# Attention and gated MLP on 8 cores: order and halves in the last two tiles

## The chip, the cores and the metric

The kernel runs as one program on the 8 cores of one Trainium2 chip. Its time is the device time of the slowest core in microseconds; smaller is better. The cores do not exchange data: each computes its own 2048 rows of the result.

## The reference

For `x` of shape (2, 8192, 1024) in float32, without biases or scales in the norm:

```python
xn = layernorm(x)                                   # over the last axis
q, k, v = xn @ Wq, xn @ Wk, xn @ Wv                 # 1024 x 1024 each
s = softmax(causal(q @ k.T) / sqrt(1024)) @ v       # one head of width 1024
gate, up = xn @ (w_gate / 127).T, xn @ (w_up / 127).T     # hidden 3072
g = silu((silu(gate) * up) @ (w_down / 127).T)
out = x + s * g
```

## The kernel before

Each core has one of the two batches and every fourth row of it, as 16 tiles of 128 query rows (`NT`), and keys in blocks of 512 rows. The first part of the program, some 616 us, normalizes all rows, computes the gated MLP for the core's own rows, stores `g`, and forms the queries already multiplied by `Wq @ Wk.T`, so that normalized rows serve as keys. The values are normalized rows too: `Wv` is applied once per tile at its end.

The attention part is a list of 72 units. A unit is one query tile against one pair of key blocks. For unit n, TensorE computes the scores (`scores`, L976), VectorE the row maximum, ScalarE the exponentials, a DMA transpose on SP's queue turns them, and three units later (`LAG`) TensorE multiplies them by the values (`values`, L993) and VectorE adds the result up (`accumulate`, L665), for the last unit of a tile into a bf16 buffer `yb`. A value product waits until VectorE has read the one before it, as all of them share one PSUM set.

A tile then ends in these steps. `yb` is transposed to `yT`: by a DMA for the first 14 tiles that end, and by TensorE for the last two, with `transpose_result` (eight transposes, L1005) and a copy out of PSUM by ScalarE (`empty_result`, L819). `project` multiplies `yT` by `Wv` (16 matmuls of 512 columns, L1020). VectorE finishes the tile (`finish`): a multiply with 1/l and `g` (L681) and an add of the residual `x` (L685). ScalarE's queue issues the store of 128 x 1024 float32 (`store_out`, L738).

The order in which tiles end is `FIN`; its last three are tile 13, tile 15 and tile 14 (places 13, 14 and 15, called `f` in the code). The last two units are (7, 15), with two key blocks, and (7, 14), with one, thus eight matmuls in its value product.

Every engine's order is written out ahead. For TensorE it is `attention_order`. Its last entries, with the steps as the lists name them, are:

```
value product of unit 70 (tile 15), projection 13,
value product of unit 71 (tile 14), transposes 15,
transposes 14, projection 15,
projection 14
```

The same list without the value products deals out three PSUM slots in turn (`SCORE_RING`, `SLOT`); `ring_free` makes the user of a slot wait for the one three entries earlier to be read. VectorE's order is a loop over the same steps: maximum, `accumulate`, `finish`. So the `finish` of tile 13 stands ahead of the `accumulate` of unit 71, on which the transposes of tile 14 wait. ScalarE's loop has the exponentials, `empty_result`, loads and, one step after a projection, `store_out`. The semaphores that the change touches are `s_vo` (projection done), `s_fo` (multiply done), `s_ad` (add done) and `s_out` (store landed).

Of the kernel before, what the change touches and what calls it, by code (L numbers as in the profile page):

```python
# [11 lines left out]
ALU = mybir.AluOpType  # L12
# [4 lines left out]
NT = 16  # L17
QR = NT * 128
DC = DM // 128
# [87 lines left out]
def tiles_of(sb):  # L107
    tiles = list(range(2 * sb, NT))
    return tiles if sb < 7 else tiles[::-1]
# [3 lines left out]
NU = len(UNITS)  # L113
UNIT = {u: n for n, u in enumerate(UNITS)}
LAST_UNIT = {sb: max(UNIT[(sb, t)] for t in tiles_of(sb)) for sb in range(8)}
FIN = [t for sb in range(8) for t in tiles_of(sb) if t // 2 == sb]
PLACE = {t: f for f, t in enumerate(FIN)}
NKB = 6
LAG = 3
# [9 lines left out]
def units_of_tile(t):  # L129
    return [UNIT[(sb, t)] for sb in range(t // 2 + 1)]  # L130
# [4 lines left out]
TAKE = {UNIT[(t // 2, t)] + LAG + (11 if t < 2 else 1): t for t in range(NT)}  # L135
PROJ = {n + (2 if t < 14 else 1): t for n, t in TAKE.items()}
# [48 lines left out]
def attention_order():  # L185


    order = []
    for n in range(STEPS):
        if n < NU:  # L190
            order.append(("qk", n))
        if 0 <= n - LAG < NU:
            order.append(("av", n - LAG))
        if n in TAKE and TAKE[n] >= 14:
            order.append(("yt", TAKE[n]))
        if n in PROJ:
            order.append(("vo", PROJ[n]))
    return order


# [6 lines left out]
def build():  # L207
# [13 lines left out]
    out_h = nc.dram_tensor("out", [QR, DM], F32, kind="ExternalOutput").ap()  # L221
# [11 lines left out]
    def at(name, shape, dtype, off):  # L233
        return nc.alloc_sbuf_tensor_at(name, shape, dtype, offset=BASE + off)
# [30 lines left out]
    linv = at("linv", [128, NT], F32, R + 29760)  # L265
# [8 lines left out]
    wv = at("wv_b", [128, DC, DM], BF16, 155648)  # L274
# [4 lines left out]
    yT = at("yT", [128, 2, DC, 128], BF16, R + 8192)  # L279
# [14 lines left out]
    def slot_of(w, cols):  # L294

        if SLOT[w] == 2:
            return pst[:, 0:cols]
        return ps[:, SLOT[w] * 1024:SLOT[w] * 1024 + cols]

    def trans_of(w):  # L300

        if SLOT[w] == 2:
            return tr[:, 0:1024]
        return psb[:, SLOT[w] * 2048:SLOT[w] * 2048 + 1024]

    def rest_of(f):

        if f >= 14:
            return xres2[:, f - 14, :], gres2[:, f - 14, :]
        return xres[:, f % 2, :], gres[:, f % 2, :]  # L310

    def sum_of(t):


        return oacc[:, t - 2 if t >= 2 else 12 + t, :]

    with contextlib.ExitStack() as es:
        def sem(name):
            return es.enter_context(nc.semaphore(name))
# [32 lines left out]
        s_rl = [sem("s_rl%d" % k) for k in range(4)]  # L352
        s_out = [sem("s_out%d" % k) for k in range(2)]
# [13 lines left out]
        s_vo = sem("s_vo")  # L367
        s_li = sem("s_li")
        s_fo = sem("s_fo")
        s_ad = sem("s_ad")  # L370
# [178 lines left out]
        def vector_prog(v):  # L549
# [31 lines left out]
            for w in NORM_ORDER:  # L581
# [8 lines left out]
                n = STEP[w]  # L590
# [14 lines left out]
                else:  # L605
                    c, t0 = w[1] // 2, 8 * (w[1] % 2) + 4
# [62 lines left out]
            def finish(t):  # L669
                f = PLACE[t]  # L670
                n = units_of_tile(t)[-1]
                v.wait_ge(s_l, n + 1)
                v.reciprocal(linv[:, t:t + 1], ls[:, n:n + 1]).then_inc(s_li, 1)
                v.wait_ge(s_li, f + 1)
                v.wait_ge(s_vo, f + 1)
                xr, gr = rest_of(f)
                if f >= 14:
                    v.wait_ge(s_rl[f - 12], 32)
                else:
                    v.wait_ge(s_rl[f % 2], 32 * (f // 2 + 1))  # L680
                v.scalar_tensor_tensor(out=sum_of(t), in0=slot_of(("vo", t), 1024),  # L681
                                       scalar=linv[:, t:t + 1], in1=gr,
                                       op0=ALU.mult, op1=ALU.mult).then_inc(s_fo, 1)
                v.wait_ge(s_fo, f + 1)
                v.tensor_add(sum_of(t), sum_of(t), xr).then_inc(s_ad, 1)  # L685
# [14 lines left out]
        def scalar_prog(a):  # L700
# [32 lines left out]
            def store_out(f):  # L733
                t = FIN[f]
                a.wait_ge(s_ad, f + 1)
                if f >= 2:
                    a.wait_ge(s_out[f % 2], 16 * (f // 2))
                a.dma_start(out=out_h[t * 128:(t + 1) * 128, :],  # L738
                            in_=sum_of(t)).then_inc(s_out[f % 2], 16)

# [7 lines left out]
            for w in ORDER:  # L748
                if w[0] == "x":
# [3 lines left out]
                    if x < 16:  # L753
                        a.wait_ge(s_tt, x + 1)
                        a.activation(out=xnq[:, x, :, :].rearrange("p c q -> p (c q)"),  # L755
                                     in_=tr[:, (x % 2) * 1024:(x % 2 + 1) * 1024],
# [6 lines left out]
                n = STEP[w]  # L763
# [14 lines left out]
                elif w[0] == "q":  # L778
                    c, t0 = w[1] // 2, 8 * (w[1] % 2)
                    a.wait_ge(s_sg, n + 1)  # L780
                    a.activation(out=qst[:, t0:t0 + 4, c, :],
                                 in_=ps[:, lo:lo + 512].rearrange("p (t q) -> p t q", q=128),
                                 func=AF.Copy).then_inc(s_sa, 1)
                else:
                    t = w[1]
# [39 lines left out]
            for n in range(STEPS):  # L825
# [17 lines left out]
                if n - 1 in PROJ:  # L843
                    f = PLACE[PROJ[n - 1]]
# [7 lines left out]
                for b, jj in VALUE_PARTS.get(n - LAG - 1, ()):  # L852
                    load_values(b, jj)
            for k in range(2):
                a.wait_ge(s_out[k], 16 * NT // 2)


        def tensor_prog(t):
# [93 lines left out]
            def ring_free(w):  # L952

                if w not in BEFORE:
                    if SLOT[w] < 2:
                        t.wait_ge(s_sa, NSTEP - 2 + SLOT[w])
                    return
                kind, k = BEFORE[w]
                if kind == "qk":
                    t.wait_ge(s_ex, k + 1)  # L960
                elif kind == "vo":
                    t.wait_ge(s_fo, PLACE[k] + 1)
                else:
                    t.wait_ge(s_ye, PLACE[k] - 13)
# [35 lines left out]
            def transpose_result(tile):  # L1000
                ring_free(("yt", tile))
                t.wait_ge(s_y, units_of_tile(tile)[-1] + 1)
                dst = trans_of(("yt", tile))
                for c in range(DC):
                    ins = t.transpose(dst[:, c * 128:(c + 1) * 128],  # L1005
                                      yb[:, PLACE[tile] % 2, c * 128:(c + 1) * 128], ident[:])
                ins.then_inc(s_yp, 1)

            def project(tile):
                f = PLACE[tile]  # L1010
                ring_free(("vo", tile))
                pr = slot_of(("vo", tile), 1024)
                if f >= 14:
                    t.wait_ge(s_ye, f - 13)
                else:
                    t.wait_ge(s_yt[f % 2], 16 * (f // 2 + 1))
                t.wait_ge(s_wv, 16 * DC)
                for c in range(DC):
                    for hf in range(2):
                        ins = t.matmul(pr[:, hf * 512:(hf + 1) * 512],  # L1020
                                       yT[:, f % 2, c, :], wv[:, c, hf * 512:(hf + 1) * 512],
                                       start=(c == 0), stop=(c == DC - 1))
                ins.then_inc(s_vo, 1)

            for kind, k in ATT:
                if kind == "qk":
                    scores(k)
                elif kind == "av":
                    values(k)
                elif kind == "yt":  # L1030
                    transpose_result(k)
                else:
                    project(k)

# [84 lines left out]
```

## Time and profile before

| what | value |
|---|---|
| time, median of 3 runs | 1160.03 us (1158.0, 1160.03, 1262.4) |
| the profiled execution | 1157.84 us |
| span of its slowest core (core 5) | 1156.3 us |
| spans of all cores | 1153.8 to 1156.3 us |
| TensorE matmul busy | 1121.3 us, 97% |
| VectorE, ScalarE, GpSimd busy | 477.6, 209.7, 92.6 us |

The span runs from the first to the last instruction of a core; the execution's own time has 1.5 us around it. TensorE is busy in almost all of the span, so a row of idle time on it is worth reading. Busy time does not show the clock: the profile lists the granted clock as a share of 2.4 GHz, and a matmul at 0.50 takes twice as long while it counts as busy all the same. Matmuls are pipelined, so that neighbours overlap in the rows: the step from one to the next is less than the duration of one.

### The profile page before, as it was taken

The numbers are of one execution on the slowest core, as the hardware profiler recorded it, in microseconds if no ns is written. First come the engines' busy times: TensorE is split into PE (matmuls) and PEld (weight loads), VectorE is DVE, ScalarE is ACT, GpSimd is POOL, SyncE is SP. The second block draws the span as 40 slices with busy tenths as digits, with TensorE's granted clock in tenths as the row PEclk, the third lists the DMA queues.
The fourth block names the chain that finished last, engine by engine and source line by source line (L and its number), as shares of the span: only waits on it lengthen the run. The fifth ranks groups of instructions, "written<-read, shape, count | busy, mean of one in ns | idle before, by whom it ended". The sixth has DMA issues, their size and how long they took to land.

```text
span 1156.3 us, 16781 instructions; the slowest of 8 cores (1153.8 to 1156.3 us)
## 1 busy us (share of the span) xinstructions
PE 1121.3 (97%) x5264; PEld 510.6 (44%) x5264; DVE 477.6 (41%) x728; ACT 209.7 (18%) x364; POOL 92.6 (8%) x159
## 2 busy tenths in 40 slices
PE   4899999999999999999999999999999999999997
PEld 2444444444444444444444444444444444444443
DVE  5643444444442123023213344544445445445554
ACT  3521111111111111011102111111121121212110
POOL 2321211111210001012100000000000000000000
PEclk9999999999999999999999999999999999999999
DMA  9879983329332762995216689769466676767771
GB/s 286 255 201 190 200 236 101 96 81 268 75 73 47 119 118 69 179 198 171 94 64 141 110 167 191 160 130 191 96 115 163 113 140 164 137 150 169 180 159 73
DMA packets 199830, 169.70 MB, mean 147 GB/s; under 512 B 159488, under 2 KB 159488, under 8 KB 198016
## 3 DMA queue, kind: packets, MB, share of 16 engines
q1 hardware_dynamic: 176480, 101.51, 37.7%
q10 hardware_dynamic: 19584, 44.05, 14.4%
q0 software_dynamic: 3680, 23.07, 13.0%
q8 instruction: 45, 0.74, 0.3%
q14 instruction: 41, 0.34, 0.1%
HBM read 119.83 MB, written 35.65 MB: 134 GB/s over the span
## 4 chain that ended last, share of the span: by engine, by line
PE 95%; DVE 1%; DMA 1%; issue 1%; ACT 1%; SPq 0%; DVEq 0%; ACTq 0%
PE ps L993 20%; PE ps L886 15%; PE ps L893 14%; PE ps L933 14%; PE ps L976 13%; PE pst L976 7%; PE ps L919 5%; PE ps L1020 3%; PE ps L904 2%; PE pst L1020 1%; DMA out<-oacc 1%; DMA xst<-xq 1%; PE pst L867 1%; ACT xnq L755 1%; DVE oacc L681 0%
## 5 line engine op out<-in xcount | busy, mean ns | idle before, releaser
L993 PE MATMUL ps<-xbuf,pT 128*128 128x512 bf16 x1088 | 246.5, 379 | 2.6 <-DVE oacc L665 1.7
L886 PE MATMUL ps<-xnq,wgu_b 128*128 128x512 bf16 x768 | 183.1, 382 | 6.3 <-ACT xnq L755 6.3
L893 PE MATMUL ps<-xnq,wgu_b 128*128 128x512 bf16 x768 | 181.8, 380 | 0.0
L933 PE MATMUL ps<-wd_b,hact 128*128 128x512 bf16 x768 | 165.9, 379 | 1.2 <-DVE hact L600 1.2
L993 PEld LDWEIGHTS ps<-xbuf,pT 128*128 128x128 bf16 x1088 | 105.9, 98 | 132.6 <-issue 6.1
L976 PE MATMUL ps<-kbuf,qt 128*128 128x512 bf16 x696 | 157.7, 379 | 0.0
L600 DVE TENSOR_TENSOR hact<-silu,ps 128x512 bf16<-128x512 bf16 x96 | 66.0, 688 | 202.8 <-PE ps L893 200.9
L886 PEld LDWEIGHTS ps<-xnq,wgu_b 128*128 128x128 bf16 x768 | 74.9, 98 | 96.0 <-issue 8.7
L933 PEld LDWEIGHTS ps<-wd_b,hact 128*128 128x128 bf16 x768 | 75.1, 98 | 92.1 <-issue 1.7
L893 PEld LDWEIGHTS ps<-xnq,wgu_b 128*128 128x128 bf16 x768 | 75.3, 98 | 91.2 <-issue 1.0
L976 PEld LDWEIGHTS ps<-kbuf,qt 128*128 128x128 bf16 x696 | 68.1, 98 | 82.1
L769 ACT ACTIVATE silu<-ps 128x512 bf16<-128x512 f32 x96 | 57.3, 597 | 250.8 <-PE ps L886 250.8
L976 PE MATMUL pst<-kbuf,qt 128*128 128x512 bf16 x392 | 88.7, 379 | 0.0
L560 DVE BATCH_NORM_STATS2 bn<-xst 128x6 f32<-128x512 f32 x64 | 44.1, 688 | 107.1 <-DMA xst<-xo 96.8
L665 DVE SCALAR_TENSOR_TENSOR oacc<-oacc,al,ps 128x1024 f32<-128x1024 f32 x42 | 53.8, 1280 | 68.1 <-PE ps L993 68.1
L623 DVE TENSOR_REDUCE mx<-ps 128x1 f32<-128x1024 f32 (+1 forms) x47 | 53.8, 1145 | 67.9 <-PE ps L976 66.6
L807 ACT ACTIVATE al<-nm 128x1 f32<-128x1 f32 x56 | 16.5, 295 | 332.6 <-DVE nm L632 332.6
L505 POOL TENSOR_SCALAR veps<-mv 128x1 f32<-128x1 f32 x64 | 40.4, 631 | 394.8 <-DVE mv L563 394.8
L976 PEld LDWEIGHTS pst<-kbuf,qt 128*128 128x128 bf16 x392 | 38.3, 98 | 46.3
L811 ACT ACTIVATE pb<-ps,nm 128x1024 bf16<-128x1024 f32 (+1 forms) x47 | 48.7, 1037 | 47.4 <-DVE nm L628 47.4
L919 PE MATMUL ps<-xnq,wb 128*128 128x512 bf16 x256 | 55.4, 379 | 1.2 <-DVE wb L604 1.2
L623 DVE TENSOR_REDUCE mx<-pst 128x1 f32<-128x1024 f32 (+1 forms) x25 | 30.1, 1203 | 38.0 <-PE pst L976 37.4
(54 smaller groups left out, 571.0 us busy)
## 6 DMA issues: line engine op xcount, KB each, us to landing
xst<-xo SPq DMA_DIRECT2D x48, 512.0 KB, 5.6
xbuf<-xn_s ACTq DMA_DIRECT2D x64, 256.0 KB, 4.3
xn_s<-xnr SPq DMA_DIRECT2D x48, 256.0 KB, 5.4
wgu_b<-wgu POOLq DMA_DIRECT2D x20, 512.0 KB, 8.3
xst<-xq SPq DMA_DIRECT2D x16, 512.0 KB, 14.9
xres<-xq ACTq DMA_DIRECT2D x16, 512.0 KB, 6.7
out<-oacc ACTq DMA_DIRECT2D x16, 512.0 KB, 3.7
wd_b<-wd POOLq DMA_DIRECT2D x3, 2048.0 KB, 31.7
```

Of the source, the lines that this page charges most:

```text
L600: v.tensor_tensor(hact[:, hb, qb * 512:(qb + 1) * 512], silu[:, n % 4, :], ps[:, lo:lo + 512], ALU.mult).then_inc(s_sv, 1)
L623: v.reduce_max(mx[:, n:n + 1], sc, axis=AX.X).then_inc(s_mx, 1)
L665: v.scalar_tensor_tensor(out=dst, in0=sum_of(t), scalar=al[:, n:n + 1], in1=ps[:, 2048:3072], op0=ALU.mult, op1=ALU.add).then_inc(s_y, 1)
L769: a.activation(out=silu[:, n % 4, :], in_=ps[:, lo:lo + 512], func=AF.Silu, scale=SCALE).then_inc(s_sa, 1)
L811: a.activation(out=pb[:, n % NP, 0:512 * nb], in_=slot_of(("qk", n), 512 * nb), func=AF.Exp, bias=nm[:, n:n + 1], scale=1.0 / 32.0, accum_ ...
L886: ins = t.matmul(ps[:, lo:lo + 512], wgu[:, hb % WG, 0, c, :], xnq[:, 4 * qb:4 * qb + 4, c, :], start=(c == 0), stop=(c == DC - 1))
L893: ins = t.matmul(ps[:, lo + 512:lo + 1024], wgu[:, hb % WG, 1, c, :], xnq[:, 4 * qb:4 * qb + 4, c, :], start=(c == 0), stop=(c == DC - 1))
L919: ins = t.matmul(ps[:, lo + hf * 512:lo + (hf + 1) * 512], wb[:, c, c0 * 128:(c0 + 1) * 128], xnq[:, t0 + 4 * hf:t0 + 4 * hf + 4, c, :], s ...
L933: ins = t.matmul(ps[:, lo + hf * 512:lo + (hf + 1) * 512], hact[:, hb, tile * 128:(tile + 1) * 128], wd[:, hb, hf * 512:(hf + 1) * 512], s ...
L976: ins = t.matmul(sc[:, 512 * i:512 * (i + 1)], qt[grp][:, tile % 4, c, :], kbuf[slot][:, :, c, :], start=(c == 0), stop=(c == DC - 1))
L993: ins = t.matmul(ps[:, 2048 + hf * 512:2048 + (hf + 1) * 512], pT[n % NPT][:, 4 * i + jj, :], xbuf[slot][:, jj, hf * 512:(hf + 1) * 512], ...
L1020: ins = t.matmul(pr[:, hf * 512:(hf + 1) * 512], yT[:, f % 2, c, :], wv[:, c, hf * 512:(hf + 1) * 512], start=(c == 0), stop=(c == DC - 1))
```

## The change

The transposes of tile 15 are issued ahead of the last value product. The projection of tile 15 is computed as eight matmuls for output columns 0 to 511, then the transposes of tile 14, then eight matmuls for columns 512 to 1023. The projection of tile 14 is done one half of the columns at a time too, and tells VectorE of each half. VectorE finishes tile 14 by halves, and ScalarE's queue stores each half of it. The number of matmuls and transposes is the same. VectorE has two instructions more, and there is one store more.

```diff
@@ attention_order
     for n in range(STEPS):
         if n < NU:
             order.append(("qk", n))
+        last = n - LAG == NU - 1
+        if last:
+            order.append(("yt", FIN[14]))
         if 0 <= n - LAG < NU:
             order.append(("av", n - LAG))
-        if n in TAKE and TAKE[n] >= 14:
-            order.append(("yt", TAKE[n]))
         if n in PROJ:
             order.append(("vo", PROJ[n]))
+            if PROJ[n] == FIN[14]:
+                order.append(("yt", FIN[15]))
     return order
@@ finish (VectorE)
                 v.wait_ge(s_li, f + 1)
+                xr, gr = rest_of(f)
+                if f == NT - 1:
+                    v.wait_ge(s_rl[f - 12], 32)
+                    for hf in range(2):
+                        cols = slice(512 * hf, 512 * (hf + 1))
+                        v.wait_ge(s_vo, f + 1 + hf)
+                        v.scalar_tensor_tensor(out=sum_of(t)[:, cols],
+                                               in0=slot_of(("vo", t), 1024)[:, cols],
+                                               scalar=linv[:, t:t + 1], in1=gr[:, cols],
+                                               op0=ALU.mult, op1=ALU.mult).then_inc(s_fo, 1)
+                        v.wait_ge(s_fo, f + 1 + hf)
+                        v.tensor_add(sum_of(t)[:, cols], sum_of(t)[:, cols],
+                                     xr[:, cols]).then_inc(s_ad, 1)
+                    return
                 v.wait_ge(s_vo, f + 1)
@@ store_out (ScalarE's queue)
+                if f == NT - 1:
+                    for hf in range(2):
+                        cols = slice(512 * hf, 512 * (hf + 1))
+                        a.wait_ge(s_ad, f + 1 + hf)
+                        a.dma_start(out=out_h[t * 128:(t + 1) * 128, cols],
+                                    in_=sum_of(t)[:, cols]).then_inc(s_out[f % 2], 16)
+                    return
...
             for k in range(2):
-                a.wait_ge(s_out[k], 16 * NT // 2)
+                a.wait_ge(s_out[k], 16 * (NT // 2 + k))
@@ project (TensorE)
                 t.wait_ge(s_wv, 16 * DC)
+                if f >= 14:
+                    for hf in range(2):
+                        for c in range(DC):
+                            ins = t.matmul(pr[:, hf * 512:(hf + 1) * 512],
+                                           yT[:, f % 2, c, :], wv[:, c, hf * 512:(hf + 1) * 512],
+                                           start=(c == 0), stop=(c == DC - 1))
+                        if f == 14 and hf == 0:
+                            transpose_result(FIN[15])
+                        else:
+                            ins.then_inc(s_vo, 1)
+                    return
@@ the loop over TensorE's order
                 elif kind == "yt":
-                    transpose_result(k)
+                    if k != FIN[15]:
+                        transpose_result(k)
```

## Rows read from the trace of the kernel before

**Rows 1.** The chain that ended last, by engine: shares of the span.
```profile
PE 95%; DVE 1%; DMA 1%; issue 1%; ACT 1%; SPq 0%; DVEq 0%; ACTq 0%
```
**Rows 2.** Timeline, core 5, TensorE: start us, us, line, count, [idle before].
```profile
1132.77 3.62 PE L1020 MATMUL ps<-wv_b,yT 128*128 128x512 bf16 x16
...
1136.22 1.89 PE L993 MATMUL ps<-xbuf,pT 128*128 128x512 bf16 x8
...
1137.94 0.61 PE L1005 MATMUL pst<-ident_b,yb 128*128 128x128 bf16 x8
...
1140.64 0.81 PE L1005 MATMUL ps<-ident_b,yb 128*128 128x128 bf16 x8 [2.08 <-DVE yb L665]
...
1141.24 5.14 PE L1020 MATMUL ps<-wv_b,yT 128*128 128x512 bf16 x16
...
1146.22 3.62 PE L1020 MATMUL pst<-wv_b,yT 128*128 128x512 bf16 x16
```
**Rows 3.** The same timeline, VectorE.
```profile
1133.11 1.28 DVE L665 SCALAR_TENSOR_TENSOR yb<-oacc,al,ps 128x1024 bf16<-128x1024 f32 x1 [0.71 <-PE ps L993]
...
1136.56 1.28 DVE L681 SCALAR_TENSOR_TENSOR oacc<-ps,linv,gres 128x1024 f32<-128x1024 f32 x1 [2.10 <-PE ps L1020]
...
1139.22 1.27 DVE L665 SCALAR_TENSOR_TENSOR yb<-oacc,al,ps 128x1024 bf16<-128x1024 f32 x1
...
1146.56 1.28 DVE L681 SCALAR_TENSOR_TENSOR oacc<-ps,linv,gres 128x1024 f32<-128x1024 f32 x1 [5.99 <-PE ps L1020]
1147.94 1.23 DVE L685 TENSOR_TENSOR oacc<-oacc,xres 128x1024 f32<-128x1024 f32 x1
1149.09 0.16 DVE L673 RECIPROCAL linv<-ls 128x1 f32<-128x1 f32 x1
...
1150.01 1.28 DVE L681 SCALAR_TENSOR_TENSOR oacc<-pst,linv,gres 128x1024 f32<-128x1024 f32 x1 [0.77 <-PE pst L1020]
```
**Rows 4.** The chain in order of time, core 5: start us, us, what.
```profile
1141.45 4.93 PE ps L1020 x16
...
1151.40 1.23 DVE oacc L685
```
**Rows 5.** Stretches of core 5: length, busy by engine, granted clock, DMA share, GB/s.
```profile
1141.00:1142.00 1.00, 1.00 (x7) 0.55 (x5) 0.00 (x0) 0.40 (x1) 0.00 (x0) 0.50 0.38 152
...
1143.00:1144.00 1.00, 1.00 (x4) 0.40 (x3) 0.00 (x0) 0.00 (x0) 0.00 (x0) 0.50 0.00 0
```
**Rows 6.** Timeline of core 7, TensorE.
```profile
1140.52 0.61 PE L1005 MATMUL ps<-ident_b,yb 128*128 128x128 bf16 x8 [2.08 <-DVE yb L665]
1140.96 3.62 PE L1020 MATMUL ps<-wv_b,yT 128*128 128x512 bf16 x16
```
**Rows 7.** The cores: span and mean granted clock.
```profile
core 5: 1156.3 us, clock 0.998
...
core 7: 1154.5 us, clock 0.998
```
**Rows 8.** Timeline, core 5: ScalarE's copy, and its queue's last two store issues.
```profile
1138.71 1.03 ACT L819 ACTIVATE yT<-pst 128x1024 bf16<-128x1024 bf16 x1 [18.62 <-PE pst L1005]
...
1149.30 4.07 ACTq L738 DMA_DIRECT2D out<-oacc  x2
```
**Rows 9.** Groups by line, 1090 to 1157: busy us, mean ns, idle before.
```profile
L976 PE MATMUL pst<-kbuf,qt 128*128 128x512 bf16 x24 | 5.5, 379 | 0.0
```
**Rows 10.** Timeline, core 5, TensorE: matmuls behind an earlier stall.
```profile
1122.41 3.61 PE L993 MATMUL ps<-xbuf,pT 128*128 128x512 bf16 x16 [1.71 <-DVE oacc L665]
```
**Rows 11.** Groups by line and form, VectorE, whole span.
```profile
L621 DVE TENSOR_TENSOR pst<-pst,maskb 128x512 f32<-128x512 f32 x3 | 2.1, 700 | 4.6 <-PE pst L976 4.6
```
**Rows 12.** Stretches of core 5 during the last store, columns as in rows 5.
```profile
1153.50:1154.00 0.50, 0.00 (x0) 0.00 (x0) 0.00 (x0) 0.00 (x0) 0.00 (x0) 1.00 0.30 115
...
1154.50:1155.00 0.50, 0.00 (x0) 0.00 (x0) 0.00 (x0) 0.00 (x0) 0.00 (x0) 0.55 1.07 442
```
**Rows 13.** DMA issues, 1110 to 1157: KB each, median us to landing.
```profile
xbuf<-xn_s ACTq DMA_DIRECT2D x2, 256.0 KB, 2.8
```

More of the change, by code:

```diff
@@ L674, in finish @@
                 v.wait_ge(s_li, f + 1)
+                xr, gr = rest_of(f)
[12 more added lines that the diff above has]
+                    return
                 v.wait_ge(s_vo, f + 1)
-                xr, gr = rest_of(f)
                 if f >= 14:
```

## The prediction

> **What bounds the kernel now.** I read the page's chain of waits first, then the timeline of TensorE and VectorE over the last 20 us, then the same stretch of the chain in order of time, the clock there, and the cores. The chain is TensorE almost everywhere, 95% of the span [rows 1], and nothing that the diff touches runs ahead of the last 20 us. So only the tail can move. On core 5, the slowest, it has four parts.
>
> First, matmuls without a gap up to the eight of the last value product, which start at 1136.22 and free their slot at 1137.94 [rows 2]. Second, a stall: the transposes of tile 15 run right behind, but those of tile 14 start only at 1140.64, after 2.08 us of idle TensorE, because VectorE first finishes tile 13 (multiply from 1136.56, then its add) and writes tile 14's result only from 1139.22 to 1140.49 [rows 2, 3]. Third, the two projections, of 16 matmuls each. The first takes 4.93 us of the chain [rows 4], as the granted clock is 0.50 from 1141 to 1144, the lower of the two levels, 1.2 GHz, right behind that stall [rows 5]. Core 7 had the same idle of 2.08 us and stayed at 2.4 GHz: its first projection spans 3.62 us against 5.14 on core 5, and the core's span is 1154.5 us [rows 2, 6, 7]. Cores 0 to 4 show 0.50 as core 5 does, core 6 does not: six of eight fell. Fourth, the last tile: multiply from 1150.01, add ending at 1152.63, a store issued at 1153.02 (1149.30 + 4.07, less the issue's own 0.35), and the end at 1156.3, which is 3.67 us behind the last add [rows 3, 4, 8].
>
> **The change, part by part**, on core 5's clock. A matmul of 512 columns takes 0.216 us from start to start (16 between 1132.77 and 1136.22), so eight take 1.72. A single one is shown as 0.379, so ends lie 0.16 behind the slot; eight transposes, shown as 0.61, take 0.45 [rows 2, 9].
>
> *Tile 15's transposes ahead of the last value product.* Their data was ready at 1134.39 (written from 1133.11, 1.28 us) [rows 3], their PSUM slot long before. They start at 1136.22, the value product at 1136.67, and it frees TensorE at 1138.39, 0.45 later than now. Who waits for it is VectorE's write of tile 14, which starts only at 1139.22 anyway: cost nothing, with 0.7 us of cover. ScalarE's copy of tile 15, 1.03 us [rows 8], now lies at 1137.0 to 1138.0, beside the value product, so the projection can start at 1138.39. No DMA is issued or passed by this step: SP and POOL have no work left, and in ScalarE's order the copy stays ahead of tile 13's store, as now.
>
> *First half of tile 15's projection ahead of tile 14's transposes.* Eight matmuls, 1138.39 to 1140.12, fill the stall. The transposes wait for the same write as today and start at the same 1140.64; 0.5 us of free TensorE is left instead of 2.08. The wait for VectorE now sits inside the projection, with its second half and the whole last projection queued behind. The new order of PSUM slots also makes these transposes wait for tile 13's multiply, over at 1137.84: no cost. ScalarE's copy (1141.4 to 1142.5) lies beside the second half.
>
> *Clock.* For so short a stall I take no fall. The row for the good end: idle of 1.71 us ahead of 16 matmuls at 1122.41, which then took 3.61 us, the full rate [rows 10]. For the bad end: 2.08 us with transposes on both sides, and a fall on six cores, which cost 5.14 less 3.62, 1.5 us, up to 1.7 with the slow transposes. Bounds 0 and 1.7; I take 0, since 0.5 lies on the side of 1.71. Filling one bank with eight matmuls and then the other keeps the rate: the lines that do so show 379 ns like the rest [rows 9]: 0.
>
> So the second half starts at 1141.09 and is done at 1142.98. VectorE's multiply of tile 15, at 1146.56 now, starts at 1143.15: **3.41 us earlier**, 1.72 from the half moved, 1.7 from the clock. The last projection runs from 1142.81 to 1146.43.
>
> *VectorE's end.* Behind the multiply of tile 15 come its add and the reciprocal of tile 14, over 2.70 us after the multiply's start: 1145.85 [rows 3]. By then the first half of tile 14's projection is done (1144.71), so VectorE, no longer TensorE, sets the end, and the idle of 0.77 us ahead of the last multiply goes. A half costs more than half: the nearest row is 700 ns for an add over 512 columns in PSUM [rows 11], against 1.23 us for 1024. Taking 533 ns (half of the columns' part of the full ones) off 1.284 and 1.225 gives 0.75 for the multiply and 0.69 for the add. With 0.10 us where one needs the other: multiply 1145.95 to 1146.70, add 1146.80 to 1147.49, multiply 1147.42 to 1148.17 (its data was done at 1146.43), add 1148.27 to 1148.96, against 1152.63 now: **3.67 us gained**, that is 3.41 upstream and 0.77 of idle, less 0.5 for halving. Bounds: exactly half each, 0.3 better; 0.1 more in each gap, 0.3 worse.
>
> *Store by halves.* The first is issued near 1147.6, beside the second half's work: nothing. The second is issued at 1149.35 if the 0.39 us between last add and issue stays, at 1149.1 if it is the 0.13 of tile 15's store (1149.30, its add over at 1149.17) [rows 3, 8]. The 512 KB store shows its first traffic some 0.8 us after issue, then 1.3 us of it, and the span ends 1.2 us later [rows 12]. Half the bytes would take off 0.65; the other bound is nothing, since two loads of 256 KB in the tail landed in 2.8 us [rows 13], where the store of 512 KB took 2.9 (1153.37 to 1156.3). I take 0.45: the end comes 3.2 us behind the last add, at **1152.2, a gain of 4.1 us**.
>
> The Trainium skill speaks against splitting (DMA: Bandwidth & Descriptors, Bandwidth): batch transfers to 1 MiB, with 138 GB/s listed for 64 KB and 341 for 1 MB. By it, as an estimate, 256 KB needs 0.8 to 1.9 us instead of 0.65, and the smaller store saves little or loses 0.6. The trace agrees only in part: inside the 512 KB store the rate was 442 GB/s [rows 12]; no row has a 256 KB store on an idle queue.
>
> Against the profiled execution, 1157.84 us (span 1156.3 and 1.5 around it), this is 1153.7. The runs shown start at 1158.0 and have their median at 1160.03, 0.2 to 2.2 us above it; I add 1.2, half of the way: **1154.9 us**. Bounds of the forecast itself: a gain of 4.6 (the issue gap and the store at their good ends) and of 3.3 (no gain in the store, longer gaps).
>
> **Rivals.** *A, the clock falls all the same.* Two groups of transposes and some idle remain. Eight matmuls at 1.2 GHz and the slow transposes cost 1.7 us wherever they lie: gain 2.4, time 1156.6. For it: six of eight cores fell, and one is enough, since the slowest counts. Against it: matmuls stand where the idle was, and 1.71 us of idle cost no clock [rows 10].
>
> *B, the second store waits for the first.* If each took its full 0.8 + 0.65 + 1.15 us one after the other from 1147.6, the end is 1152.8: gain 3.5, time 1155.5. Against it: the issues lie 1.7 us apart, and traffic fills only 0.65 of it.
>
> *C, the other side: a long stretch at half rate.* If the fall comes with tile 15's transposes, ahead of 1138.4, and holds to the end of the last projection, each of 32 matmuls takes 0.216 us more: 6.9 lost against 4.1 gained, slower by 2.8, 1161.8 us. It decides from 19 matmuls on (4.1 / 0.216). Against it: the fall on core 5 cost 1.5 us, which is seven matmuls at half rate, and the next projection ran its 16 in 3.62 us [rows 2].
>
> *D, it does not do what it says.* Tile 14's transposes are no earlier at all; only the half projection is, and it needs ScalarE's copy, which has 0.4 us of slack. Were that copy over 2 us late, or did something ahead of the tail set the time of an execution (2 us between those shown), it would not differ from before: 1158 to 1160.
>
> **How the numbers follow.** Forecast 0.60, A 0.20, B 0.06, C 0.04, D 0.10. Low end: 1157.84 less 4.6, and half a microsecond for another execution, 1152.7. High end: A from the median is 1157.6, and on to D's lower edge, 1158.6. Outside are C, most of D and some scatter, together 0.2. A measurement of this kernel can tell about 2%, 23 us, from no change, and the whole tail is 20 us: faster by more 0.01, within 0.98, slower by more 0.01.
>
> **What would show it.** In the changed profile: eight projection matmuls between the last value product and tile 14's transposes, with near 0.5 us free ahead of those; granted clock 1.00 through the projections (0.50 is A, or C if it lasts); VectorE without idle from the multiply of tile 15 to the last add, which ends 5.8 us behind that start, halves at 0.75 and 0.69; 3.2 us from last add to end. The prediction is wrong if near 2 us of idle remain ahead of tile 14's transposes, if a half takes over 0.9 us, or if the end stays 3.7 us behind the last add.

## The result, and the profile after

The changed kernel takes 1154.34 us (median of 6 executions, lowest 1153.61), the kernel before beside it 1159.09 us (lowest 1157.82): 4.75 us less, a ratio of 0.996 with a 95% interval of 0.9945 to 0.9974. It is a gain clear of the scatter and far inside 2%. In a few executions, of any of these kernels, the cores of a whole die run longer at a lower clock (the highest here 1271.22 us), and every comparison, time and span below leaves those out. So taken, the medians are 1154.23 and 1158.80 us, 4.57 us apart. The profiled execution has 1153.61 us, 4.23 below the one before, and its slowest core, core 1, a span of 1152.1 us.

TensorE and ScalarE on core 1, timeline (start us, us, engine, line, count, [idle before]):

```profile
1133.16 3.62 PE L1054 MATMUL ps<-wv_b,yT 128*128 128x512 bf16 x16
...
1136.61 0.61 PE L1028 MATMUL pst<-ident_b,yb 128*128 128x128 bf16 x8
...
1137.06 1.89 PE L1016 MATMUL ps<-xbuf,pT 128*128 128x512 bf16 x8
1137.37 1.02 ACT L842 ACTIVATE yT<-pst 128x1024 bf16<-128x1024 bf16 x1 [16.90 <-PE pst L1028]
...
1138.78 1.89 PE L1044 MATMUL ps<-wv_b,yT 128*128 128x512 bf16 x8
...
1141.03 0.61 PE L1028 MATMUL ps<-ident_b,yb 128*128 128x128 bf16 x8 [0.36 <-DVE yb L668]
1141.47 1.89 PE L1044 MATMUL ps<-wv_b,yT 128*128 128x512 bf16 x8
...
1143.20 3.62 PE L1044 MATMUL pst<-wv_b,yT 128*128 128x512 bf16 x16
```

The last value product (L1016) stands behind tile 15's transposes, and the eight matmuls of tile 15's first half run where TensorE was idle for 2.08 us [rows 2]; 0.36 us is left. ScalarE's copy is over at 1138.39, ahead of the half at 1138.78 that needs it. Both halves and the last projection run at full rate: 1.89 for eight, 3.62 for 16, against 5.14 us for the first 16 before. The clock in the stretch where it was 0.50 before [rows 5], columns as there:

```profile
1141.00:1142.00 1.00, 0.97 (x11) 0.77 (x12) 0.00 (x0) 0.21 (x1) 0.00 (x0) 1.00 0.82 336
1142.00:1143.00 1.00, 1.00 (x7) 0.40 (x5) 0.00 (x0) 0.81 (x1) 0.00 (x0) 1.00 0.01 4
```

VectorE and the stores' issues:

```profile
1143.54 1.28 DVE L697 SCALAR_TENSOR_TENSOR oacc<-ps,linv,gres 128x1024 f32<-128x1024 f32 x1 [2.58 <-PE ps L1044]
1144.93 1.23 DVE L701 TENSOR_TENSOR oacc<-oacc,xres 128x1024 f32<-128x1024 f32 x1
1146.07 0.15 DVE L676 RECIPROCAL linv<-ls 128x1 f32<-128x1 f32 x1
...
1146.47 0.75 DVE L684 SCALAR_TENSOR_TENSOR oacc<-pst,linv,gres 128x512 f32<-128x512 f32 x1 [0.24 <-DVE linv L676]
1147.32 0.69 DVE L689 TENSOR_TENSOR oacc<-oacc,xres 128x512 f32<-128x512 f32 x1
1147.93 0.74 DVE L684 SCALAR_TENSOR_TENSOR oacc<-pst,linv,gres 128x512 f32<-128x512 f32 x1
1148.78 0.69 DVE L689 TENSOR_TENSOR oacc<-oacc,xres 128x512 f32<-128x512 f32 x1
```

The row at 1146.47 names its releaser: the multiply of tile 14's first half waited for VectorE's own reciprocal and no longer for TensorE, as the whole multiply did for 0.77 us in [rows 3]. The last add ends at 1149.47. Of two issues that the timeline merges, the second follows from start and length (1148.50 + 1.40, less the issue's own 0.34):

```profile
1148.50 1.40 ACTq L758 DMA_DIRECT2D out<-oacc  x2
```

So the last store is issued at 1149.56, 0.09 us behind its add, and the span ends 2.63 us behind that add, where it was 3.67.

**One measure for all that follows.** Cores reach the tail at different times, by stalls far ahead of it. I therefore count (in us) from the start of tile 13's projection (zero; L1020 at 1132.77 in [rows 2], L1054 at 1133.16 here) on each of the 8 cores of a profiled execution. "Last add" is its end on that count, "tail" what lies between it and the end of the span. "Fallen" cores show the clock at 0.50 in tile 15's projection. These are figures of one execution each. The mean core's span is the mean of all eight over all executions of a run, and is 1155.5 to 1155.6 us for the kernel before on each of the three chips used.

| kernel | fallen cores | last add | tail, mean (range) | end, mean (range) |
|---|---|---|---|---|
| before | 6 | 19.86, others 18.18 | 3.63 (3.51 to 3.90) | 23.07 (21.79 to 23.76) |
| after | 0 | 16.32 | 2.55 (2.36 to 2.90) | 18.87 (18.67 to 19.22) |

### The profile page after: what moved, and what is told of

It is laid out like the page before. It is cut to its first block, busy times and chain, and to the rows that moved or that the text cites. A ratio compares the mean times of both kernels' runs of the same rounds, so it can differ in the third digit from the quotient of the medians.

```text
span 1152.1 us, 16788 instructions; the slowest of 8 cores (1150.1 to 1152.1 us)
## 1 busy us (share of the span) xinstructions
PE 1119.8 (97%) x5264; PEld 510.0 (44%) x5264; DVE 478.2 (42%) x730; ACT 209.6 (18%) x364; POOL 92.6 (8%) x159
## 3 DMA queue, kind: packets, MB, share of 16 engines
q0 software_dynamic: 3680, 23.07, 13.1%
## 4 chain that ended last, share of the span: by engine, by line
PE 95%; DMA 2%; DVE 1%; issue 1%; ACT 1%; ACTq 0%; SPq 0%; DVEq 0%
PE ps L1016 20%; PE ps L909 15%; PE ps L916 14%; PE ps L956 14%; PE ps L999 12%; PE pst L999 7%; PE ps L942 5%; PE ps L1054 3%; PE ps L927 2%; DMA pT<-pb 2%; PE pst L1054 1%; DMA xst<-xq 1%; PE pst L890 1%; ACT xnq L778 1%; PE ps L1044 0%
## 5 line engine op out<-in xcount | busy, mean ns | idle before, releaser
L1016 PE MATMUL ps<-xbuf,pT 128*128 128x512 bf16 x1088 | 246.5, 379 | 2.6 <-DVE oacc L668 1.7
L1016 PEld LDWEIGHTS ps<-xbuf,pT 128*128 128x128 bf16 x1088 | 105.8, 98 | 132.5 <-issue 6.5
```

The costliest lines, as they stand in the source:

```text
L1016: ins = t.matmul(ps[:, 2048 + hf * 512:2048 + (hf + 1) * 512], pT[n % NPT][:, 4 * i + jj, :], xbuf[slot][:, jj, hf * 512:(hf + 1) * 512], ...
```

## Experiments

Each comes with its edit, what was expected, what was measured, and what follows. In the edits "..." stands for lines left out, and some comments are added for the reader.

### The two parts of the change by themselves

`e1_order` keeps TensorE's part and finishes and stores tile 14 whole:

```diff
-                if f == NT - 1:          # finish and store_out: the two branches
-                    for hf in range(2):  # by halves are taken out
...
-                        else:
+                        elif hf == 1:
                             ins.then_inc(s_vo, 1)
```

> TensorE's part of the change alone: transposes of tile 15 forward, tile 15's projection by halves around the transposes of tile 14; tile 14 is finished and stored whole. The measure is the stretch from the start of tile 13's projection to the end of the core's span: 23.5 us before on a core whose clock fell (21.9 on one whose clock did not), 18.9 to 19.0 after. My theory: the order gives 3.4 us, the halves give almost nothing on VectorE (about 0.1) and 1.0 in the end of the store, so 20.1 here: last multiply 3.4 us behind the start of tile 15's multiply and not waiting for VectorE, last add over at 16.4, end 3.7 behind it; time about 1155.5. Rival (the halves carry the gain, because VectorE is the bound at the end): 21 or more. Clock 1.00 through the projections by both.

Measured: 1155.83 us against 1159.01 before, ratio 0.998 (0.9964 to 0.9995); the mean core's span is 1152.84. No core fell, last add at 16.46 on all eight, tail 3.67, end 20.12 (19.99 to 20.32). Core 7:

```profile
1144.06 1.28 DVE L684 SCALAR_TENSOR_TENSOR oacc<-ps,linv,gres 128x1024 f32<-128x1024 f32 x1 [2.58 <-PE ps L1024]
1145.45 1.23 DVE L688 TENSOR_TENSOR oacc<-oacc,xres 128x1024 f32<-128x1024 f32 x1
1146.59 0.15 DVE L676 RECIPROCAL linv<-ls 128x1 f32<-128x1 f32 x1
1147.51 1.28 DVE L684 SCALAR_TENSOR_TENSOR oacc<-pst,linv,gres 128x1024 f32<-128x1024 f32 x1 [0.77 <-PE pst L1024]
```

The whole multiply waits 0.77 us for TensorE, exactly as before, and still the last add ends only 0.14 us later than with halves (16.46 to 16.32). The order is worth 3.40 us on a fallen core; on VectorE the halves are worth 0.14.

`e2_halves` is the complement, TensorE's order as before:

```diff
+        if n in TAKE and TAKE[n] >= 14:          # the order as before
+            order.append(("yt", TAKE[n]))
...
-                if f >= 14:
+                if f == 15:                      # only tile 14 by halves
                     for hf in range(2):
```

> The other part alone: TensorE's order as before, only tile 14's projection, finish and store by halves. My theory: the stall of 2.08 us and the fall of the clock stay; VectorE then runs without idle from tile 15's multiply, 5.9 us to the last add, and the end comes 2.6 us behind it: 22.3 us from the start of tile 13's projection on a fallen core (20.7 on another), 1.2 less than before; time about 1157.7. Rival (halves matter for more than the store): 21.5 or less on a fallen core. Rival (they gain nothing without the order): 23.5.

Measured: 1157.61 us, 1.4 less than before, ratio 0.9992 (0.9982 to 1.0003), an interval that has 1 in it; the mean core's span, 1154.23, is 1.34 less. Six cores fell. They have their last add at 19.73, the two others at 18.04 and 18.09; tail 2.54. So this part takes 0.13 us off VectorE and 1.1 off the tail, whatever the order does, and the parts add up: 3.40 + 0.14 + 1.1 = 4.6, against 4.6 from the fallen cores before (mean end 23.48) to the kernel after (18.87). On the mean core, over all executions, they are 2.73 and 1.34, together 4.07, against 4.2 to 4.3 for the whole change (1151.3 in the kernel after).

### Is it the clock, the half moved, or the transposes?

`e3_filler` puts eight matmuls that nobody reads into the stall of the kernel before:

```diff
+            def filler():
+                ring_free(("vo", FIN[14]))
+                fl = slot_of(("vo", FIN[14]), 1024)
+                for c in range(DC):
+                    t.matmul(fl[:, 0:512], yb[:, 0, c * 128:(c + 1) * 128], wv[:, c, 0:512],
+                             start=(c == 0), stop=(c == DC - 1))
...
             def transpose_result(tile):
+                if tile == FIN[15]:
+                    filler()
```

> The kernel before, with eight matmuls of 512 columns whose result nobody reads put into the stall ahead of tile 14's transposes. No useful work moves, so only the clock can change. My theory: with the stall filled to 0.5 us the clock stays at 1.00 on all cores and all show 21.9 us from the start of tile 13's projection, against 23.5 before on six of eight; time about 1157.3. Rival (the clock falls with the transposes or the end of the stream, not with the stall): some cores still show 0.50 and 23.5 us. The first projection spans 3.6 us by the first and 5.1 by the second.

Measured: 1157.58 us, ratio 0.9986 (0.9977 to 0.9995), 1.4 us faster with more work (the mean core 1.1, 1154.47). Core 7:

```profile
1138.34 0.61 PE L1014 MATMUL pst<-ident_b,yb 128*128 128x128 bf16 x8
1138.79 1.89 PE L1004 MATMUL ps<-wv_b,yb 128*128 128x512 bf16 x8
1141.04 0.61 PE L1014 MATMUL ps<-ident_b,yb 128*128 128x128 bf16 x8 [0.36 <-DVE yb L665]
1141.48 3.62 PE L1029 MATMUL ps<-wv_b,yT 128*128 128x512 bf16 x16
```

Idle is 0.36 us and the projection behind it is at full rate; so on all eight cores, which have their last add at 18.18 or 18.19, where the fallen ones before have 19.86. The clock alone is worth 1.68 us, and the rest of the order's 3.40, 1.72, is the half projection itself.

`e4_no_fill` takes the half projection out of the stall of the kernel after and leaves tile 15's transposes forward:

```diff
                 if f >= 14:
+                    if f == 14:
+                        transpose_result(FIN[15])
                     for hf in range(2):
...
-                        if f == 14 and hf == 0:
-                            transpose_result(FIN[15])
-                        else:
+                        if f == 15 or hf == 1:
                             ins.then_inc(s_vo, 1)
```

> The kernel after, but with tile 14's transposes ahead of both halves of tile 15's projection, so that TensorE is idle some 2.1 us again. My theory: the clock falls again on most cores, the start of tile 15's multiply comes 1.7 later from the half that did not move and up to 1.7 later from the clock: 22.3 us from the start of tile 13's projection on a fallen core, 20.6 on one that stays, against 18.9; time about 1157.5. Rival (moving tile 15's transposes forward is what kept the clock): no core falls, 20.6 everywhere, about 1156.

Measured: 1158.36 us, ratio 1.0 (0.9986 to 1.0014). The idle time is back to 2.08 us and four of eight cores fell (0, 3, 4, 5). Here core 0, fallen, and core 1, not:

```profile
1140.83 1.01 PE L1028 MATMUL ps<-ident_b,yb 128*128 128x128 bf16 x8 [2.09 <-DVE yb L668]
1142.06 4.48 PE L1046 MATMUL ps<-wv_b,yT 128*128 128x512 bf16 x15 [0.22 <-issue]
```
```profile
1141.06 0.61 PE L1028 MATMUL ps<-ident_b,yb 128*128 128x128 bf16 x8 [2.08 <-DVE yb L668]
1141.51 3.62 PE L1046 MATMUL ps<-wv_b,yT 128*128 128x512 bf16 x16
```

Ends at 22.24 to 22.64 and at 20.51 to 20.61, as expected for the two kinds. The time was expected lower, about 1157.5: the medians of executions also carry what happens ahead of the tail, and agree with the stretch only to about 1 us. The kernel to set beside this one is `e2_halves`, which has the same halves and tile 15's transposes in their old place. Its last adds are the same (19.73 and 18.04), and so is the mean core's span, 1154.31 here and 1154.23 there. So tile 15's transposes moved forward keep no clock and give no time by themselves; the rival falls.

`e11_half_filler` is `e3_filler` with four matmuls instead of eight:

```diff
-                for c in range(DC):
+                for c in range(4):
...
-                             start=(c == 0), stop=(c == DC - 1))
+                             start=(c == 0), stop=(c == 3))
```

> The kernel before with four idle-filling matmuls of 512 columns, whose result nobody reads, instead of eight: TensorE is idle 1.2 us ahead of tile 14's transposes (2.08 before, 0.36 with eight). My theory: that is under the 1.71 us that cost no clock earlier in the program, so no core falls, 21.9 us from the start of tile 13's projection on all of them. Rival (with transposes on both sides the clock falls on a shorter stall than in the midst of 512-column matmuls): some cores at 23.5 us.

Measured: 1157.2 us, ratio 0.9984 (0.9975 to 0.9993), last add at 18.18 on all eight cores, none fallen, behind an idle time of 1.22 us. Core 2, where one of the 16 records is missing:

```profile
1142.39 0.61 PE L1014 MATMUL ps<-ident_b,yb 128*128 128x128 bf16 x8 [1.22 <-DVE yb L665]
1143.06 3.40 PE L1029 MATMUL ps<-wv_b,yT 128*128 128x512 bf16 x15
```

Half of the filling keeps all of the clock. The half projection was thus more than the clock needed, but its other 1.72 us comes from its being useful work.

### What shortened the tail

`e5_one_store` finishes tile 14 by halves but stores it whole:

```diff
                 if f == NT - 1:
-                    for hf in range(2):
-                        ...
+                    a.wait_ge(s_ad, f + 2)
```

> The kernel after, with tile 14 still finished by halves but stored with one transfer of 512 KB behind the second add. It asks what makes the end come 2.6 us behind the last add instead of 3.6. The measure is the stretch from the start of tile 13's projection to the end of the span: 18.9 after. My theory: two things, the issue of a tile's first store, which comes 0.4 us behind its add while that of the second half comes 0.07 behind, and half the bytes, 0.65 us. So here last add at 16.3, issue at 16.7, end at 19.9; time 1.0 above the kernel after. Rival (only the bytes): issue at 16.4, end at 19.6. Rival (neither; the position of the last add does it): end at 18.9.

Measured: 1154.80 us beside 1159.07, ratio 0.9951 (0.9932 to 0.997). Last add at 16.32, tail 3.10 (2.93 to 3.26), end 19.42, where I expected 19.9. On core 6 the last add runs from 1149.15 for 0.69, to 1149.84, and the issues are:

```profile
1146.66 3.61 ACTq L756 DMA_DIRECT2D out<-oacc  x2
```

The second is at 1146.66 + 3.61 - 0.35 = 1149.92, 0.08 behind the add. So the issue gap of 0.40 was gone with one store as well; my theory tied it to the first store of a tile and missed, and the rival's 19.6 is nearer. With the bytes not halved the tail is 3.10 against 2.55 and 2.75 (two executions of the kernel after), so half the bytes are worth 0.35 to 0.55. The other part lies between `e1_order` (3.67) and here (3.10): 0.57, of which the gap is 0.32. The other 0.25 lies between the issue and the end, 3.27 there and 3.02 here for the same 512 KB, and stays open.

`e10_wait_order` asks where the gap comes from, in the kernel before:

```diff
-                a.wait_ge(s_ad, f + 1)
                 if f >= 2:
                     a.wait_ge(s_out[f % 2], 16 * (f // 2))
+                a.wait_ge(s_ad, f + 1)
```

> The kernel before, with one edit: ScalarE's queue waits for the earlier store of the same buffer first and for the add second, instead of the other way round. My theory: the 0.40 us between the last add and the issue of the last store are the waits that stand behind the add's; they are then passed beforehand, the issue comes 0.08 behind the add, and the end 0.3 earlier: 23.2 us on a fallen core, tail 3.3 us. Rival (the gap belongs to the last store as such): issue 0.40 behind the add, 23.5, tail 3.6.

Measured: 1159.24 against 1159.12 us, ratio 1.0004 (0.9994 to 1.0013). The last issue comes 0.34 behind its add (core 0: add 1150.67 + 1.23, issues in the row below, so 1152.24), tail 3.55. The order of the waits is worth 0.05; the theory falls, and the rival's tail of 3.6 is the nearer one.

```profile
1148.52 4.07 ACTq L738 DMA_DIRECT2D out<-oacc  x2
```

What the other 0.27 us of the gap is stays open. It shows at the last tile's first store, in the kernels before and after alike (0.40 and 0.49), not at tile 15's (0.13), and not where a wait for an earlier half or tile 15's second store stands ahead of it. With SP as the issuer, in the next run, the first half's store doesn't show it.

`e8_sp_stores` issues the two half stores from SP:

```diff
+            for hf in range(2):                      # at the end of SP's program
+                cols = slice(512 * hf, 512 * (hf + 1))
+                s.wait_ge(s_ad, NT + hf)
+                s.dma_start(out=out_h[t * 128:(t + 1) * 128, cols],
+                            in_=sum_of(t)[:, cols]).then_inc(s_last, 16)
```

> The kernel after, with tile 14's two half stores issued by SP, which has nothing left to do, instead of ScalarE. My theory: the end hangs on the transfer and not on who issues it; the first half's issue comes about 0.1 behind its add instead of 0.49, but that one lies beside the second half's work; end at 18.9, same time as the kernel after. Rival (ScalarE's issue is part of the end): end at 18.6 or less. Rival (SP is slower to wake up): 19.1 or more.

Measured: 1154.71 us over five executions, ratio to before 0.9964 (0.9949 to 0.998), last add 16.32, tail 2.89 (2.50 to 3.42), end 19.21. That is the figure of the second rival (19.1 or more), but not its cause, a slow wake-up. Core 3, VectorE's two adds and SP's issues:

```profile
1147.75 0.69 DVE L697 TENSOR_TENSOR oacc<-oacc,xres 128x512 f32<-128x512 f32 x1
...
1148.52 1.79 SPq L489 DMA_DIRECT2D out<-oacc  x2
1149.21 0.69 DVE L697 TENSOR_TENSOR oacc<-oacc,xres 128x512 f32<-128x512 f32 x1
```

The first issue is 0.08 us behind its add (1148.44), where ScalarE's was 0.49 behind, and the second, at 1148.52 + 1.79 - 0.33 = 1149.98, is 0.08 behind too. So SP issues as soon behind an add as ScalarE does at its best, and the 0.15 to 0.34 that the tail is longer than in the two executions of the kernel after lies behind the issue. There the tails of single cores spread from 2.36 to 3.09. Another issuer brings no gain; whether stores from SP take longer isn't settled.

### Further in the same direction

VectorE is still idle for 2.58 us ahead of tile 15's multiply. `e6_both_halves` finishes tile 15 by halves too:

```diff
-                if f == NT - 1:
+                if f >= 14:
...
-                        v.wait_ge(s_vo, f + 1 + hf)
+                        v.wait_ge(s_vo, 2 * f - 13 + hf)
...
```

In the lines left out TensorE also signals `s_vo` behind tile 15's first half, and ScalarE's queue stores each half of tile 15.

> The kernel after, with tile 15 finished and stored by halves too: its first half's multiply and add can run beside tile 14's transposes, where VectorE is idle now for 2.58 us. My theory: VectorE is the bound at the end, so 0.9 to 1.0 us goes: last add over at 15.4 instead of 16.3, from then on bound by the last projection (done at 13.7), end at 18.0 from the start of tile 13's projection; time about 0.9 below the kernel after. Rival (the four stores of 256 KB get in each other's way, or the added VectorE instructions eat it up): 18.9 or more.

Measured: last add at 15.32 (expected 15.4), 1.00 us earlier than in the kernel after, tail 2.56, end 17.88. Ratio to before 0.9954 (0.9935 to 0.9972), on three executions only, 1153.59 to 1155.44 us; the 0.9 us expected of the time is not shown by them. The mean core's span is 1150.63, 0.7 less than in the kernel after.

`e7_write_first` is `e6_both_halves` and lets VectorE write tile 14's result between tile 13's multiply and add:

```diff
+                if f == 13:
+                    accumulate(NU - 1)
                 v.wait_ge(s_fo, f + 1)
                 v.tensor_add(sum_of(t), sum_of(t), xr).then_inc(s_ad, 1)
```

> As the kernel with both tiles by halves, and VectorE writes tile 14's result ahead of tile 13's add, so that tile 14's transposes no longer wait for VectorE. My theory: transposes of tile 14 at 7.4 instead of 7.9 with no idle ahead of them, last projection done at 13.1, last add over at 14.9, end at 17.5; time 1.4 below the kernel after. Rival (VectorE's work of the last tiles is now the bound and the add of tile 13 only moves into it): end at 18.0, as without it.

Measured: last add at 15.56, end 18.21, **later** than without it (15.32 and 17.88), where I expected 14.9 and 17.5, and past the rival's 18.0; two executions give no ratio. Core 0 shows why:

```profile
1140.55 1.22 DVE L700 TENSOR_TENSOR oacc<-oacc,xres 128x1024 f32<-128x1024 f32 x1
1140.78 0.61 PE L1028 MATMUL ps<-ident_b,yb 128*128 128x128 bf16 x8
...
1141.90 0.35 ACTq L761 DMA_DIRECT2D out<-oacc  x1
...
1142.41 1.02 ACT L842 ACTIVATE yT<-ps 128x1024 bf16<-128x1024 bf16 x1 [3.78 <-DVE oacc L700]
...
1143.69 3.61 PE L1044 MATMUL pst<-wv_b,yT 128*128 128x512 bf16 x16 [0.57 <-ACT yT L842]
```

Tile 14's transposes are early, at 7.39 and with no idle time ahead, as I had worked out. But their copy stands in ScalarE's queue behind tile 13's store, and that waits for the add that was moved back. The last projection then waits 0.57 us for the copy. I had priced VectorE's and TensorE's order and not what was queued on the third engine.

`e9_best` is `e7_write_first` with the copy ahead of the store, and takes both reciprocals early:

```diff
-                if n - 1 in PROJ:
+                if n - 2 in PROJ and PLACE[PROJ[n - 2]] == 13:
+                    store_out(13)                  # behind the copy of tile 14
+                if n - 1 in PROJ and PLACE[PROJ[n - 1]] != 13:
...
+                    for u in (FIN[14], FIN[15]):   # behind accumulate(NU - 1)
+                        m = units_of_tile(u)[-1]
+                        v.reciprocal(linv[:, u:u + 1], ls[:, m:m + 1]).then_inc(s_li, 1)
```

> Both tiles by halves and tile 14's write ahead of tile 13's add, as in the run before this, and in addition ScalarE copies tile 14's transposes ahead of tile 13's store (there the copy was queued behind that store, which waits for the later add, and the last projection waited 0.57 us for it), and VectorE takes both reciprocals early. Measured in the stretch from the start of tile 13's projection. My theory: no TensorE idle left in it, last projection starts at 9.55, last add over at 14.9 (15.3 with both tiles by halves alone, 16.3 in the kernel after), end at 17.4; time 1.4 below the kernel after if nothing ahead of the tail interferes. Rival (VectorE's work behind the moved add is the bound): last add at 15.3 or later.

> The kernel after, unchanged, run beside the others on the same chip, for comparison: 18.9 us from the start of tile 13's projection to the end, last add over at 16.3, clock 1.00 through the projections on all cores, time 4 to 5 us below the kernel before. If the clock's part was luck of that execution, some core shows 0.50 there and the first projection's second half takes 3.4 us.

Measured on one chip, the second being the kernel after, unchanged:

| kernel | last add | tail | end | mean span of all cores | time, median |
|---|---|---|---|---|---|
| before | | | | 1155.57 (20 executions) | 1159.12 |
| after again | 16.32 | 2.75 | 19.06 | 1151.31 (4) | 1153.88 |
| `e9_best` | 14.83 | 2.45 | 17.28 | 1150.09 (5) | 1154.22 |

No core of either fell. `e9_best` ends 1.6 to 1.8 us earlier in the tail, where 1.5 was expected, and 1.22 earlier on the mean core. The copy did it: the last projection starts at 9.56 where it was 10.30 in `e7_write_first`, and from there to the last add it is 5.27 us where it was 5.26, so the early reciprocals show no gain: by the chain of waits TensorE's last projection sets the end again. The expected 1.4 us in the time is missed. The time, that of the slowest core, is the same as in the kernel after: ratios to before of 0.9954 (0.9942 to 0.9967) and 0.9955 (0.9942 to 0.9969). It doesn't beat the kernel after by the metric. The slowest core is chosen by what happened to it ahead of the tail. Core 6 of `e7_write_first` has 1155.3 us where core 3 has 1149.2, and it starts tile 13's projection at 1137.37 where core 3 starts it at 1131.02. Among its waits of TensorE (us, times, longest) are:

```profile
PE ps L1016 <- DMA pT<-pb: 1.8, 1, 1.8
...
PE ps L1016 <- DVE oacc L665: 1.6, 1, 1.6
```

## Why the prediction held, point by point

- **What bounds it, and where the gain can be.** Right. The mean core's span fell by 4.2 to 4.3 us over all executions, and the tail's mean end by 4.0 to 4.2 (23.07 to 18.87 and 19.06), so the gain lies in the tail.
- **Transposes of tile 15 forward: nothing.** Right, and `e4_no_fill` beside `e2_halves` shows that by themselves they give nothing.
- **Half projection in the stall: 1.72 us.** Right: 3.40 by `e1_order` less 1.68 by `e3_filler`. I had stated 0.5 us of free TensorE; the timeline shows 0.36, as it counts from the modelled end of a matmul, 0.16 behind its slot.
- **Clock: no fall, 1.7 us.** Right, and shown by adding work (`e3_filler`) and by taking it away (`e4_no_fill`). No core fell in either of the two executions of the kernel after that were profiled. This was rival A's ground (0.20) and it lost.
- **VectorE.** Tile 15's multiply was forecast at 3.41 us earlier and lies at 10.38 against 13.79. The halves took 0.75 and 0.69, as scaled down from whole ones. The term that was off is the gap behind the reciprocal, 0.24 for 0.10. The chain of waits has three waits of VectorE's own queue in it (for the reciprocal, the loaded rows and the projection), where a gap of 0.10 has one. The last add came 3.54 us earlier on fallen cores, not 3.67. That VectorE sets the end and that the halves give it little was right: they are worth 0.14 (`e1_order`), where 0.77 of idle less 0.5 for halving makes 0.27.
- **Store by halves: mis-sized.** I forecast a tail 0.45 us shorter and it is 1.08 shorter (3.63 to 2.55; 2.54 in `e2_halves`). Two terms were too small. I had kept the 0.39 us between add and issue, which went to 0.09. And I had put half the bytes at 0.45, with 0.65 as the most: from issue to end it is 0.77 less (3.23 to 2.46). By `e5_one_store`, where only the store differs, it is 0.35 to 0.55. Two executions of the same kernel differ by 0.20 in the tail (2.55 and 2.75), so how much of the 0.77 the bytes are stays open.
- **The Trainium skill's rule on batching** (DMA: Bandwidth & Descriptors, Bandwidth) would have made the half store slower per byte and its gain vanish. Its figures are of loads from HBM issued by GpSimd. The trace doesn't agree for these stores: in the kernel after, the fullest half microseconds of the two transfers show 381 and 406 GB/s, little below the whole one's 442 [rows 12], and the span ends sooner.

```profile
1149.50:1150.00 0.50, 0.00 (x0) 0.00 (x0) 0.00 (x0) 0.00 (x0) 0.00 (x0) 1.00 0.99 381
...
1150.50:1151.00 0.50, 0.00 (x0) 0.00 (x0) 0.00 (x0) 0.00 (x0) 0.00 (x0) 1.00 1.04 406
```

- **Rival B** (second store behind the first): no, tails are shorter, not longer. **C** (long stretch at half rate): in no profile; a fall always cost 1.6 to 1.7 us. **D**: the transposes of tile 14 are indeed no earlier (7.87 in both), and ScalarE's copy was in time.
- **The number.** 1154.9 forecast, 1154.34 measured. The sizes missed work against each other: 0.13 less on VectorE, 0.63 more in the tail. From the start of tile 13's projection I had the end at 19.43 on core 5 and it is 18.87 on the mean core, so the stretch gained 4.6 us on a fallen core where I forecast 4.1; 4.6 is the upper bound that I gave. That the profiled execution, at 1153.61, still hits the 1153.7 of the sum is in part luck: its slowest core reached the tail 0.39 us later than core 5 had before. Of the 1.2 us added for other executions 0.7 were there (1154.34 less 1153.61).

## What to carry to other kernels

At a tail, fill a stall of the matmul engine with a piece of the next product that is already possible: it pays twice where the stall would lower the clock, here 1.72 us for the work and 1.68 for the clock, and half of that filling keeps the clock. Splitting the last tile paid through its store, not through the vector engine, whose saved waiting is mostly eaten by longer halves. Splitting the tile before it did pay there, by 1.00 us, since VectorE was idle ahead of it. When an instruction is moved back on one engine, look for who waits on it in the other queues and what is queued behind that waiter; `e7_write_first` started tile 14's transposes 0.48 us earlier and ended its last add 0.24 later.

## What the runs showed of the hardware

- Behind 2.08 us of idle TensorE between groups of transposes, the clock went from 2.4 to 1.2 GHz on 6, 6, 4 and 4 of eight cores in four profiled executions (before, `e2_halves`, `e4_no_fill`, `e10_wait_order`). Behind 1.22 us it fell on none of eight, and behind 0.36 on none in the seven executions profiled that had it (six kernels). An earlier stall of 1.71 to 1.80 us, amid matmuls of 512 columns, cost none of eight cores its clock in any of these four executions: the 16 matmuls behind it took 3.61 us. Which cores fall is not fixed: 6 and 7 were spared before, 3 and 5 in `e2_halves`.
- A fall cost nearly the same whether it began in the eight transposes or behind them, 1.6 to 1.7 us by the last add.
- With a last store of 256 KB from ScalarE's queue, issued 0.08 to 0.09 us behind its add, the span ended 2.3 to 3.1 us behind that add, with one of 512 KB 2.9 to 3.3 (`e5_one_store`). The same tail differs by 0.2 to 0.9 us between cores of one execution.
- In the kernels before and after, ScalarE's queue issues the last tile's first store 0.40 and 0.49 us behind its add, and other stores at 0.08 to 0.13. SP issues it at 0.08. The cause is open.
- The time of 8 cores hides a gain that the mean core has: 1.22 us in `e9_best` against the kernel after.
